# FFN base-weight loads moved into the rolled loop of an attention phase

**Profiler page.** How to read it: one execution, slowest core, us unless ns; L and a number is a source line. 1 busy time by engine, 2 the same in 40 slices (tenths; PEclk the granted TensorE clock), 3 DMA queues, 4 the chain that set the end, 5 groups by cost and what they waited for, 6 DMA issues and landing times.

```text
span 1826.8 us, 36639 instructions
## 1 busy us (share of the span) xinstructions
PE 1658.4 (91%) x13931; PEld 1095.0 (60%) x13931; DVE 1438.0 (79%) x3038; ACT 816.3 (45%) x1338; POOL 168.9 (9%) x416
## 2 busy tenths in 40 slices
PE   2487889899999857999999999999999999999987
PEld 1476777787778644655565555656556565555643
DVE  7999777799999635478787887878878787887877
ACT  6699657588888733023333232332323333232331
POOL 1000022122222100000000000000000000000000
PEclk7698979799999857999999999999999999999999
DMA  1164679999999562324334242342423324242321
GB/s 49 41 168 94 160 205 273 283 243 263 277 264 262 166 145 59 104 47 90 85 65 110 58 106 67 75 98 63 103 63 87 86 63 109 58 103 71 77 52 38
DMA packets 353725, 220.60 MB, mean 121 GB/s; under 512 B 299872, under 2 KB 321648, under 8 KB 353648
## 3 DMA queue, kind: packets, MB, share of 16 engines
q1 hardware_dynamic: 353344, 219.42, 48.2%
q10 hardware_dynamic: 304, 0.13, 0.1%
HBM read 76.56 MB, written 71.64 MB: 81 GB/s over the span
## 4 chain that ended last, share of the span: by engine, by line
PE 55%; DVE 3%; DMA 1%; issue 0%; ACT 0%; POOL 0%; SPq 0%
PE tw_y L1650 6%; PE tw_y L1651 6%; PE tw_y L1649 6%; PE tw_h L1660 6%; PE tw_h L1728 6%; PE tw_ubank L1637 3%; PE tw_ubank L1639 3%; PE tw_ubank L1638 3%; PE tw_y L1716 3%; PE tw_y L1718 3%; PE tw_y L1717 3%; PE tw_r L1696 1%; PE tw_r L1692 1%; PE tw_gram L1669 1%; PE tw_gram L1671 1%; PE tw_gram L1670 1%
## 5 line engine op out<-in xcount | busy, mean ns | idle before, releaser
L1852 ACT ACTIVATE tw_q<-tw_yb 128x1024 bf16<-128x1024 f32 x32 | 33.8, 1057 | 429.0 <-DVE tw_yb L1549 429.0
L1660 PE MATMUL tw_h<-w_quant,tw_qT 128*128 128x512 bf16 x512 | 117.2, 382 | 4.8 <-DMA tw_qT<-tw_q 3.8
L1879 POOL TENSOR_TENSOR tw_s<-tw_v,tw_mhalf 128x1 f32<-128x1 f32 x32 | 48.6, 1518 | 752.8 <-DVE tw_v L1560 752.8
L1728 PE MATMUL tw_h<-w_quant,tw_q2T 128*128 128x512 bf16 x512 | 115.7, 379 | 2.1 <-DMA tw_q2T<-tw_q 2.1
L1824 ACT ACTIVATE tw_hb<-tw_hb 128x1024 f32<-128x1024 f32 x32 | 33.8, 1057 | 154.9 <-DVE tw_hb L1971 154.9
L256 PE MATMUL tok_out<-w_ffn,tok_g 128*128 128x256 f32 x192 | 64.7, 422 | 39.3 <-DVE w_ffn L404 30.2
L1716 PE MATMUL tw_y<-w_ffn,tw_uTh 128*128 128x512 f16 x256 | 97.3, 380 | 0.0
L1649 PE MATMUL tw_y<-w_ffn 128*128 128x512 f16 x256 | 97.0, 379 | 0.0
L1650 PE MATMUL tw_y<-w_ffn 128*128 128x512 f16 x256 | 97.0, 379 | 0.0
L1651 PE MATMUL tw_y<-w_ffn 128*128 128x512 f16 x256 | 97.0, 379 | 0.0
L1649 PE MATMUL tw_y<-w_ffn,tw_xT 128*128 128x512 f16 x256 | 97.0, 379 | 0.0
(11 more groups left out here) (581 smaller groups left out, 4951.8 us busy)
## 6 DMA issues: line engine op xcount, KB each, us to landing
w_quant<-x_scratch SPq DMA_DIRECT2D x64, 512.0 KB, 4.9
x_scratch<-tok_st SPq DMA_DIRECT2D x64, 256.0 KB, 4.3
x_scratch<-w_quant SPq DMA_DIRECT2D x32, 512.0 KB, 3.2
xp_scratch<-w_quant SPq DMA_DIRECT2D x32, 512.0 KB, 5.7
tw_x<-x_scratch SPq DMA_DIRECT2D x32, 512.0 KB, 4.6
out<-tw_ob SPq DMA_DIRECT2D x32, 512.0 KB, 5.2
w_ffn<-in_L_ffn_w SPq DMA_DIRECT2D x32, 256.0 KB, 3.9
w_ffn<-in_L_ffn_W_org SPq DMA_DIRECT2D x8, 512.0 KB, 5.8
```

The costliest lines, as they stand in the source:

```text
L1660: last = pe.matmul(h[:, cols], qT[:, kt, :], w["w1"][:, kt, cols], start=(kt == 0), stop=(kt == KT - 1))
L1728: last = pe.matmul(h[:, cols], q2T[:, kt, :], w["w3"][:, kt, cols], start=(kt == 0), stop=(kt == KT - 1))
```

**Starting point.**

| | before |
|---|---|
| time, median of 3 | 1830.18 us |
| profiled execution, its own time | 1828.53 us |
| its span | 1826.8 us |
| TensorE busy in the span | 1658.4 us (91%) |
| VectorE | 1438.0 us (79%) |
| ScalarE | 816.3 us (45%) |
| DMA queue of the kernel, share of 16 engines | 48.2%, 219.42 MB |

**Computes.**

```python
h = h + _L0_attn_ref(_layernorm(h), Wqk_w, Wqk_b, Wv_w, Wv_b, Wo_w, Wo_b)   # 8 heads, softmax
h = h + _L0_ffn_ref(_layernorm(h), W_org, lora_down, lora_up, lora_keys, Wq)
# in _L0_ffn_ref: base  = einsum('bsi,oi->bso', x, W_org)               W_org 1024 x 1024
#                 delta = einsum('be,bser,ero->bso', coeffs, x @ lora_down, lora_up)
#                                       lora_down 8 x 1024 x 64, lora_up 8 x 64 x 1024
```

**Change tried.**

`W_org` is loaded in the loop, one tile in every second step; `lora_down` comes two tiles per step in steps 0 to 3, `lora_up` one per step in steps 4 to 7. On all engines the loop ends at step 24, not 28, so it has eight turns, one for each tile of `W_org`, and four more steps are written out behind it.

```diff
                     def ffn_in(b, turn, k):
 
-                        if not isinstance(b, int) or b >= KT:
-                            return
-                        for t in range(2 * b, min(2 * b + 2, KT)):
-                            sp.dma_start(w["raw_org"][:, t, :], dram["org"][t * P:(t + 1) * P, :]).then_inc(s["ffn"], 16)
-                        for kt in range(4 * b - 16, 4 * b - 12):
-                            if 0 <= kt < KT:
+                        if not isinstance(b, int):
+                            if k == 0:
+                                sp.dma_start(w["raw_org"][:, bass.ds(turn - 4, 1), :].rearrange("p a d -> p (a d)"),
+                                             dram["org"][bass.ds((turn - 4) * P, P), :]).then_inc(s["ffn"], 16)
+                        elif b < RT:
+                            for kt in (2 * b, 2 * b + 1):
                                 sp.dma_start(w["raw_down"][:, kt, :].rearrange("p (e r) -> p e r", e=EXPERTS),
                                              dram["down"][:, kt * P:(kt + 1) * P, :].rearrange("e p r -> p e r"))\
                                   .then_inc(s["ffn"], 16)
-                        for j in range(2 * b - 12, 2 * b - 10):
-                            if 0 <= j < RT:
-                                sp.dma_start(w["raw_up"][:, j, :],
-                                             dram["up"].rearrange("e r o -> (e r) o")[j * P:(j + 1) * P, :]).then_inc(s["ffn"], 16)
+                        elif b < 2 * RT:
+                            j = b - RT
+                            sp.dma_start(w["raw_up"][:, j, :],
+                                         dram["up"].rearrange("e r o -> (e r) o")[j * P:(j + 1) * P, :]).then_inc(s["ffn"], 16)
...
-                                  (ffn_in, 0), (bias_rows, 0), (quant_out, -1), (quant_in, 1)], 8, 28)
+                                  (ffn_in, 0), (bias_rows, 0), (quant_out, -1), (quant_in, 1)], 8, 24)
```

More of the change, by code:

```diff
@@ L892, in _ @@
                                   (out_bias, -2), (project_v, 0), (score1, 0), (out_a, -2), (values_a, -1), (out_b, -2),
-                                  (values_b, -1)], 8, 28)
+                                  (values_b, -1)], 8, 24)
                 @block.scalar
@@ L960, in _ @@
                     pipeline(act, [(exps, -1), (high_1, -4), (keys, 0), (o_out, -2), (p_out, -1), (norm_x, 2), (high, 2),
-                                   (integers, 0), (norm_1, -3), (sizes, -5)], 8, 28)
+                                   (integers, 0), (norm_1, -3), (sizes, -5)], 8, 24)
                 @block.gpsimd
@@ L1008, in pow0 @@
                         pool.tensor_tensor(nb0[:], nb0[:], mone[:], ALU.mult).then_inc(s["nb0"], 1)
-                    pipeline(pool, [(pow1, -3), (pow0, 3)], 8, 28)
+                    pipeline(pool, [(pow1, -3), (pow0, 3)], 8, 24)
                 @block.vector
@@ L1181, in _ @@
                     pipeline(dve, [(low_1, -4), (stats_1, -3), (o_low, -2), (norm_a, 3), (prepare, 3), (quantum, 0),
-                                   (mean_out, -4), (keep, 0), (softmax, 0), (x_low, 2), (norm_o, -1), (residual, -2)], 8, 28)
+                                   (mean_out, -4), (keep, 0), (softmax, 0), (x_low, 2), (norm_o, -1), (residual, -2)], 8, 24)
         with ExitStack() as sub:
```

**After the run.** New time over old: 0.9934, so faster.

The changed kernel takes 1817.07 us (median of 10 runs, 1813.76 to 1823.38) against 1830.95 us (median of 10, 1821.83 to 1834.03). The ratio is 0.9934, 95% interval 0.9917 to 0.9952: 0.5 to 0.8% faster, 9 to 15 us. The profiled execution took 1817.4 us; its span is 1815.7 us, 11.1 us shorter than before.

The account below looks back on a forecast made before the run. The prediction took transfers to bound the written-out steps, and TensorE and VectorE the later ones, with the DMA nearly full. A gain of 13 us less 4.5 for the loop, about 9 us, gave 1821 us, range 1808 to 1833.

Parts of the forecast that it names:

- the transfers set the pace of the written-out steps: From 280 to 360 us, transfers rather than TensorE and VectorE set the pace, losing about 20 us at most.
- The forecast of 10 to 16 us given back: In the written-out steps, less and rearranged weight loading was to recover 10 to 16 of the 20 us lost.
- Two of the signs: From 280 to 360 us: TensorE's clock falling to 0.74, and 752 matmuls issued where the later pace would give 1004.
- Where the relief comes from: First eight steps: 4 MB leave; in steps 4 and 5 one lora_up tile replaces four of lora_down; 10 to 16 us back.
- The charge on the loop: Over 16 loop steps, 24 GB/s more leaves no DMA slack: 0.2 to 0.4 us per step, 3 to 6 us.
- The sum of 13 less 4.5: Whole kernel: 13 us given back in the written-out steps, less 4.5 us charged on the loop, about 9 us gained.
- The way to the other side: In 16 loop steps, waiting 1 us each for a transpose costs 16 us against a gain of 8, giving 1838 us.
- The longer written-out end: The additional steps written out behind the loop were forecast to cost about nothing.

**Why the prediction was right.**

The main cause: in the four steps 4 to 7 the DMA had more to move than a step of TensorE and VectorE covers, and the change halves the extra load there, from 1 to 0.5 MB of FFN weights per step. These four steps fall from 58.5 to 47.4 us, 11.1 us, and the span falls by 11.1. With no weights in them, in a run that loads all of them in the loop, they took 45.2 us. Of the 11.1 us, 4.7 are time in which TensorE no longer waits and 6.4 are matmuls that run faster: before, its granted clock fell to 0.50 (1.2 GHz) after such waits, and it was 1.00 (2.4 GHz) in all four steps of the changed kernel. The rest of the attention is about as before: 43.4 us for 43.2 in steps 0 to 3, 185.7 for 186.1 in the next 16 steps.

- **That the transfers set the pace of the written-out steps, right.** The prediction read this from a DMA share over 1, a clock of 0.74 and too few matmuls from 280 to 360 us, and put the loss there at 20 us at most. In the changed kernel TensorE issues 894 matmuls in that stretch for 752, 11.3 us at the later pace. The forecast of 10 to 16 us given back holds. Two of the signs carry it, the clock and the matmuls. The share of the DMA does not: it is 1.09 in the steps 4 to 7 before and 1.08 in the changed kernel, which moves 298 GB/s there for 274. That the overloaded steps moved fewer bytes per us is left open by the runs; a plain cap on bytes would not give it.
- **Where the relief comes from, half right.** The prediction counted two things: 4 MB of W_org leaving the first eight steps, and one tile of lora_up standing in steps 4 and 5 where four of lora_down stood. The first alone shows no gain clear of the noise: with W_org in the loop and lora_down and lora_up where they were, the kernel took 1827.58 us against 1829.36 (ratio 0.9984, 0.9956 to 1.0012), and steps 4 to 7 took 60.0 us. The second is the source of the gain, but needs the first: with W_org put back into steps 0 to 3 beside lora_down, steps 4 to 7 stayed fast at 46.9 us while steps 0 to 3 grew from 43.4 to 51.1, and the kernel kept a ratio of 0.9975 (0.9951 to 1.0000). So W_org's leaving paid for lora_down's coming earlier.
- **The charge on the loop, not per step.** The prediction charged 0.2 to 0.4 us per loop step, 3 to 6 us, for 24 GB/s more. From step 10 to step 24 nothing of it shows: 158.5 us in the changed kernel (370.8 to 529.3), 158.8 before (380.2 to 539.0) and 158.4 with W_org put back into steps 0 to 3 (372.6 to 531.0). In the steps 8 and 9, the first of the loop, the changed kernel takes 27.2 us where the kernel with W_org put back takes 22.7, and the difference goes with the clock. The rows of these two steps, of before, of the changed kernel and of the one with W_org put back (the third column from the end is the granted clock):

```profile
352.90:380.20 27.30, 26.25 (x274) 22.44 (x274) 21.81 (x55) 18.30 (x38) 5.62 (x20) 0.81 0.89 224
...
343.60:370.80 27.20, 26.26 (x274) 22.59 (x274) 21.74 (x55) 19.03 (x38) 5.61 (x20) 0.81 0.88 247
...
349.90:372.60 22.70, 21.99 (x277) 18.17 (x274) 21.60 (x55) 18.40 (x38) 5.72 (x20) 1.00 1.05 273
```

These 4.5 us may be a price of W_org in the loop, as large as the charge, or a delay left by the steps ahead of them, as before the change, where the loop carries no weights; no run parts the two. The sum of 13 less 4.5 was 9 us, and the measured gain is 12.1 us by the ratio (9 to 15). That the forecast came near is in part luck: its charge, spread over all steps of the loop, was right neither in its place nor in its form.

- **The way to the other side, half right and only with twice the load.** The prediction's slower case was a loop whose full DMA makes each step wait 1 us. With all FFN weights in the loop, 0.5 MB per step instead of 0.25, the 16 steps took 194.6 us instead of 185.7, and the kernel 1823.5 us against 1828.75 (ratio 0.9977, 0.9951 to 1.0002). But not each step waited: four of the 16 took 57.0 us for 45.4, in two places where TensorE stood still and its clock then fell.
- **The longer written-out end costs about nothing, as forecast.** The first and the last start of the steps 24 to 31 are 607.9 - 529.3 = 78.6 us apart, 619.6 - 539.0 = 80.6 before.

A rival was that SyncE's in-order queue is the limit, held for 5.5 and 5.8 us by four tiles of lora_down while transposes stand behind them. With the same tiles started by ScalarE in the same steps the kernel took 1827.76 us against 1829.36 (ratio 0.9993), and several transposes still took 4 to 5 us to issue. The steps 6 and 7 before, whose two tiles of lora_up took only 1.3 and 1.5 us to issue, were nearly as slow as 4 and 5. The long issues are therefore read as a sign of full DMA engines more than as the cause; ScalarE was held in turn and SyncE waited up to 6.9 us for it, so a share of the queue isn't excluded. How much of the price is the bytes and how much the 256 B pieces of lora_down stays open: in pieces of 2 KB the steps 4 to 7 took 53.0 us, between the two, and the kernel 1824.46 us against 1828.75 (0.9959 to 1.0003).

**What to carry to other kernels.**

Count the background loads against each step, not against the phase: a step has some DMA room beside its own transfers, and what goes beyond it delays the pipeline. Here 0.25 MB per loop step cost nothing from step 10 on, and 0.5 MB in each of 16 steps cost 8.9 us more; moving a load pays only if its old step is over the limit and its new one under it. Stages that have not started yet leave room in the first steps, but that is used up too: from 0 to 1 MB per step cost 2 to 3 us over four steps, hardly more than the noise, and 1.5 MB cost 7 to 8 us more.

Look at the clock as well as at the wait. With all weights in the loop most of the price came in two places, not as a little in every step: TensorE idled for a few us, and then its clock fell. In the steps 4 to 7 the slower clock was 6.4 of the 11.1 us that the change saved. A change that keeps the delay from reaching TensorE at all saves both.

**What the runs showed of the hardware.**

- Under a full DMA the issue of a transfer itself is long on the sequencer. Two tiles of lora_down took 1.05 us to issue in step 0 of the changed kernel; four took 5.54 and 5.82 us in steps 4 and 5 of the kernel before. The 256 B pieces have a part in it: the same four tiles in pieces of 2 KB took 2.64 and 2.45 us. One transpose took from 1.23 to 4.96 us in the changed kernel.

The lines are of SyncE's queue, of the changed kernel (start us, us, what):

```profile
252.55 1.23 SPq L738 DMA_TRANSPOSE c_room<-w_quant  x1
...
258.89 1.05 SPq L697 DMA_DIRECT2D w_ffn<-in_L_ffn_lora_down  x2
...
336.20 4.96 SPq L743 DMA_TRANSPOSE c_room<-w_quant  x1
```

- The mix of loads, stores and transposes kept up 281 GB/s where the pace was still full. These are 225 us of the later steps, of the kernel before and then of the changed kernel, in the columns of the stretches above:

```profile
375.00:600.00 225.00, 216.01 (x2720) 179.94 (x2719) 212.74 (x526) 185.68 (x370) 55.43 (x195) 1.00 0.97 265
```

```profile
375.00:600.00 225.00, 216.11 (x2721) 180.39 (x2718) 210.85 (x519) 186.51 (x371) 54.45 (x190) 1.00 1.00 281
```

The same work of TensorE and VectorE stands beside 16 GB/s more, with a DMA share of 1.00: a share of 1 on this count is not yet a limit that the engines feel. The steps 4 to 7 of the changed kernel ran at 1.08 with the granted clock at 1.00.

- TensorE's clock fell to half after it had stood nearly idle. In the kernel before it was busy for 0.35 us from 320 to 324 us, and in the 8 us behind that the granted clock was 0.50 (1.2 GHz), with 49 matmuls for 93 in 8 us at 1.00 (2.4 GHz).
